# A Mamba, attention and feed-forward chain on one core: windows written out, or run in hardware loops

## The chip, the cores and the metric

The kernel runs on one core of a Trainium2 chip. Its metric is the device time in microseconds of one execution. A core has five instruction streams, each in its own order: TensorE (PE, matrix multiplications, with weight loads PEld beside them), VectorE (DVE), ScalarE (ACT), GpSimd (POOL) and SyncE (SP, which here only issues DMAs). They keep each other in step with semaphores.

## The reference

Inputs are 16 sequences of 256 tokens with 128 channels, in float32. Four sublayers are applied, each as `x = x + f(layernorm(x))`:

```python
x = x + mamba(layernorm(x))      # selective scan, 256 channels, 16 states
x = x + ffn(layernorm(x))        # two layers of local attention + GELU feed-forward
x = x + power_attn(layernorm(x)) # 16 heads of 8, |q.k|^2 with gates
x = x + ffn(layernorm(x))        # the same weights as above

# the scan of the first:
h = exp(d_l[:, :, None] * A) * h + (d_l * x_l)[:, :, None] * b_l[:, None, :]
y_l = einsum('ben,bn->be', h, c_l)
# one of the two layers of ffn:
q, k, v = split(shift_token(x) @ wqkv, 3)
q, k = rotary_xpos(l2norm(q) * qs, l2norm(k) * ksc)
x = x + local_attention(q, k, v) @ wo
h = layernorm(shift_token(x)) * lg + lb
a, g = split(h @ w1 + b1, 2)
x = x + (a * gelu(g)) @ w2 + b2
```

## The kernel before, in words

X holds all 16 sequences for the whole run, 128 tokens to a partition block. The work of one sequence is cut into small named steps, and each step belongs to one engine and to one of three stages. The engines work in windows: in window k an engine does its steps of stage 0 for sequence k, those of stage 1 for sequence k-1 and those of stage 2 for sequence k-2, in one fixed order that a list gives (`M_ORDER`, `F_ORDER`, `P_ORDER`). So three sequences are in flight, and there are 18 windows for 16 sequences. Three kinds of window exist: M for the Mamba sublayer, F for the attention and feed-forward layers, P for the power attention. M and P are run by `run_windows`. F is run by `run_layers`, which lets the two layers of one call follow each other without a pause: 2 x 16 sequences, 34 windows; there are two calls.

Each engine has one semaphore for each stage, and every step raises it by one when it ends. A step waits, by `wait_ge(semaphore, value)`, for the steps it needs, and for the last readers of the buffer that it overwrites. The value is worked out from the sequence's number and the step's place in the list:

```python
def __call__(self, i, step):
    return (i + (AHEAD - 1)) * len(self.steps) + (self.index[step] + 1)
```

Buffers have two halves, chosen by the window's parity. In the kernel before, k is a Python number, so every value is a constant and every address is fixed.

The steps of F that are named below: qk0 and qk1 project to queries and keys (line 623), sq0 squares them on ScalarE (722), ss0 sums (814), cl0 clips (819), lr0 and rn0 take logarithm and exponential of it (731, 736), kn0 multiplies (824), qa, qb and qs turn by the rotary table on VectorE, GpSimd and VectorE (830, 898, 837), T10 and T11 transpose (638), Te00 and Te11 copy that out (742), xT transposes the next sequence (615), hT copies that out (809), s00 gives scores (648, 653), pT111 transposes weights (666), z2 adds to Z (887), zc takes the next sequence from Z (804). The digit 0 or 1 is the half of the sequence. ve, rv and hn normalize (910, 913, 875). In M, bx (502) multiplies into PSUM and h (509) is the scan over it, eight of each for each sequence.

SyncE loads constants and x at the start, four sets of weights between layers, and stores the result at the end.

Of the kernel before, what the change touches and what calls it, by code (L numbers as in the profile page):

```python
# [82 lines left out]
def run_windows(eng, stages, step, count):  # L83


    n = 1 + max(stages.stage.values())

    def window(k, parity, live):
        for s in stages.order:
            lag = stages.stage[s]  # L90
            if lag in live:
                step(s, k - lag, (parity - lag) % 2)

    for k in range(1, count + n):
        window(k, k % 2, [lag for lag in range(n) if 1 <= k - lag <= count])

# [48 lines left out]
def run_layers(eng, stages, step, count):  # L148


    n = 1 + max(stages.stage.values())
    assert n == 3 and count % 2 == 0

    def window(k, parity, live, layer_of):
        for s in stages.order:
            lag = stages.stage[s]
            if lag in live:
                layer = layer_of(lag)
                step(s, layer, k - lag - layer * count, (parity - lag) % 2)

    for k in range(1, 2 * count + n):
        window(k, k % 2, [lag for lag in range(n) if 1 <= k - lag <= 2 * count], lambda lag: int(k - lag > count))


def build(nc, ins, out):
    with ExitStack() as ctx:
# [1027 lines left out]
        @block.tensor  # L1194
        def _(pe):
            credit(pe, pe_m, pe_f, pe_p)
            pe.wait_ge(loaded, 16 * NC)
            run_windows(pe, pe_m, lambda s, i, b: m_pe(pe, s, i, b), NSEQ)
            for call in range(CALLS):
                if call:  # L1200
                    run_windows(pe, pe_p, lambda s, i, b: p_pe(pe, s, i, b), NSEQ)
                run_layers(pe, pe_f, lambda s, layer, at, b: f_pe(pe, s, (2 * call + layer) * NSEQ + at, b,
                                                                  2 * call + layer + 1), NSEQ)

        @block.scalar
        def _(act):
            credit(act, act_m, act_f, act_p)
            act.wait_ge(loaded, 16 * NC)
            act.wait_ge(const_set, 11)
            nc.scalar.activation(m_A[:], mw["A_log"][:], ACT.Exp).then_inc(const_set, 1)  # L1210
            act.wait_ge(ln_z, NSEQ)
            run_windows(act, act_m, lambda s, i, b: m_act(act, s, i, b, i), NSEQ)
            for call in range(CALLS):
                if call:
                    act.wait_ge(zeroed, 2)
                    nc.scalar.preload_act_table_set("natural_log_exp_and_others")
                    run_windows(act, act_p, lambda s, i, b: p_act(act, s, i, b), NSEQ)
                nc.scalar.preload_act_table_set("natural_log_exp_and_others")
                run_layers(act, act_f, lambda s, layer, at, b: f_act(act, s, (2 * call + layer) * NSEQ + at, b), NSEQ)

        @block.vector
        def _(dve):
            credit(dve, dve_m, dve_f, dve_p)
            ln_dve(dve, 0, (x_loaded, 16 * NSEQ))
            dve.wait_ge(loaded, 16 * NC)
            dve.wait_ge(const_set, 12)
            nc.vector.tensor_scalar(m_A[:], m_A[:], -1.0, None, ALU.mult).then_inc(const_set, 1)
            nc.vector.tensor_tensor(m_inc[:], m_taps[:], mw["in_w"][:].unsqueeze(1).broadcast_to([P, CONV, E]),
                                    ALU.mult).then_inc(const_set, 1)
            nc.vector.memset(m_u[DD:DD + 1, :], 1.0).then_inc(const_set, 1)  # L1230
            run_windows(dve, dve_m, lambda s, i, b: m_dve(dve, s, i, b, i), NSEQ)
            ln_dve(dve, 1, dve_m.at(NSEQ, "x"))
            for call in range(CALLS):
                if call:
                    run_windows(dve, dve_p, lambda s, i, b: p_dve(dve, s, i, b, i), NSEQ)
                    ln_dve(dve, 3, pool_p.at(NSEQ, "x"))
                dve.wait_ge(ln_z, (2 + 2 * call) * NSEQ)
                run_layers(dve, dve_f, lambda s, layer, at, b: f_dve(dve, s, (2 * call + layer) * NSEQ + at, b, at,
                                                                     2 * call + layer + 1), NSEQ)

                dve.wait_ge(*dve_f.at((call + 1) * 2 * NSEQ, "z2"))
                for half_ in range(LN_PARTS):
                    q = slice(half_ * LN_PART, (half_ + 1) * LN_PART)
                    nc.vector.tensor_tensor(X[:, q, :], X[:, q, :], Z[:, q, :], ALU.add).then_inc(x_done, LN_PART)
                if call == 0:
                    ln_dve(dve, 2, (x_done, NSEQ))
# [129 lines left out]
```

## Time and profile before

| | us |
|---|---|
| median of three timed runs | 3154.61 (3153.85 to 3155.85) |
| the profiled execution, its own time | 3154.61 |
| its span in the profile | 3152.8 |
| TensorE busy | 2699.7 (86% of the span) |
| TensorE weight loads busy | 1825.4 (58%) |
| VectorE busy | 2472.1 (78%) |
| ScalarE busy | 2254.9 (72%) |
| GpSimd busy | 1352.2 (43%) |
| granted TensorE clock, mean | 0.954 of full speed |

Times are from one execution recorded by the hardware profiler. A share of busy time is a mean over stages that differ, so the table does not say which engine sets the time. Register, branch and semaphore instructions have no rows in the profile; what they take is seen only as a gap between the rows of an engine. An engine's rows may overlap a little, as one instruction's start is laid over the end of the one before.

### The profile page before, as it was taken

Reading aid. Unit: us, or ns where it says so; the run is one execution under the profiler, and the core shown is the slowest. Engines: PE = TensorE matmul, PEld = TensorE weight load, DVE = VectorE, ACT = ScalarE, POOL = GpSimd, SP = SyncE. Lnnn points to the kernel's source line nnn. Section 1 sums busy time; section 2 is a strip of 40 time slices with the busy share of each in tenths; the row PEclk is TensorE's granted clock in tenths of the full one; section 3 lists DMA queues with packets and bytes.
Section 4 is the critical chain, followed back from the end, with each engine's and each line's share of the span. In section 5 each row is a group of like instructions: output and inputs, shape, how many; then the busy total and the mean of one; then the engine's idle time right before and its main releaser. Section 6 shows DMA issues by size and latency. Waiting matters only on the chain. (4 is left out here: it accounts for less than half of the span.)

```text
span 3152.8 us, 55672 instructions
## 1 busy us (share of the span) xinstructions
PE 2699.7 (86%) x18784; PEld 1825.4 (58%) x18784; DVE 2472.1 (78%) x3831; ACT 2254.9 (72%) x5987; POOL 1352.2 (43%) x1073
## 2 busy tenths in 40 slices
PE   4888888579999999999669999995799999999996
PEld 2444444246666666666447777774566666666664
DVE  6999999767777777777468888887677777777773
ACT  4888888357767677677459999994577766777673
POOL 4666666535545455454310000001445544455452
PEclk9999999789999999999879999997899999999997
DMA  3000000000000000000000000000000000000000
GB/s 88 1 1 1 1 1 1 1 1 2 1 1 1 12 12 1 2 1 1 23 1 2 2 1 2 1 2 1 1 1 1 1 1 12 12 1 1 1 1 27
DMA packets 17237, 17.75 MB, mean 6 GB/s; under 512 B 3997, under 2 KB 14942, under 8 KB 16862
## 3 DMA queue, kind: packets, MB, share of 16 engines
q1 hardware_dynamic: 16958, 14.19, 1.5%
q8 instruction: 155, 2.54, 0.3%
q14 instruction: 124, 1.02, 0.1%
HBM read 12.09 MB, written 2.10 MB: 5 GB/s over the span
## 5 line engine op out<-in xcount | busy, mean ns | idle before, releaser
L906 POOL TENSOR_TENSOR f_p<-f_p,f_rs 128x512 f32<-128x512 f32 (+1 forms) x256 | 320.9, 1253 | 735.9 <-DVE f_rs L855 735.9
L751 ACT ACTIVATE f_p<-pair,f_nm 128x128 f32<-128x128 f32 (+1 forms) x1024 | 389.0, 392 | 192.5 <-DVE f_nm L844 191.7
L898 POOL TENSOR_TENSOR f_qb<-f_kn,f_tab 128x512 f32<-128x512 f32 x256 | 444.2, 1756 | 173.5 <-DVE f_kn L824 173.5
L547 POOL TENSOR_TENSOR m_hc<-m_h,m_c 128x512 f32<-128x512 f32 x256 | 328.5, 1304 | 170.9 <-DVE m_h L509 169.7
L509 DVE TENSOR_TENSOR_SCAN m_h<-m_a,pair 128x1024 f32<-128x1024 f32 x128 | 292.1, 2282 | 2.9
L705 PE MATMUL bank<-f_hnT,f_w 128*128 128x256 f32 (+1 forms) x768 | 214.0, 402 | 80.9 <-DVE f_u L881 77.7
L623 PE MATMUL pair<-f_wqkv,f_hT 128*128 128x512 f32 x512 | 256.9, 625 | 9.8 <-DVE f_kn L824 7.9
L814 DVE TENSOR_REDUCE f_ss<-f_sq 128x16 f32<-128x1024 f32 x128 | 155.2, 1212 | 139.5 <-ACT f_sq L722 139.5
L407 PE MATMUL bank<-m_hc,ident 128*128 128x512 f32 x512 | 258.5, 651 | 4.7 <-POOL m_hc L547 4.7
L666 PE MATMUL pair<-ident,f_p 128*128 128x128 f32 x1536 | 245.8, 283 | 16.6 <-POOL f_p L906 6.9
L1160 POOL TENSOR_TENSOR X<-X,p_y 128x256 f32<-128x256 f32 x16 | 11.7, 730 | 567.6 <-DVE p_y L1154 567.6
L830 DVE TENSOR_TENSOR f_qa<-f_kn,f_tab 128x1024 f32<-128x1024 f32 x128 | 240.3, 1877 | 0.2
L465 ACT ACTIVATE m_a<-m_delta,m_A 128x255 f32<-128x255 f32 x512 | 216.0, 495 | 25.1 <-DVE m_h L509 24.0
L680 PEld LDWEIGHTS pair<-f_pT,f_v 128*64 128x64 f32 x3072 | 149.7, 136 | 141.6 <-issue 139.0
L844 DVE TENSOR_REDUCE f_nm<-pair 128x4 f32<-128x512 f32 (+1 forms) x256 | 208.6, 815 | 12.2 <-PE pair L653 10.1
L837 DVE TENSOR_TENSOR f_qa<-f_qa,f_qb 128x1024 f32<-128x1024 f32 x128 | 185.1, 1446 | 41.0 <-POOL f_qb L898 41.0
L653 PE MATMUL pair<-f_kT,f_qT 64*128 64x128 f32 (+1 forms) x2048 | 212.9, 327 | 0.0
L751 ACT ACTIVATION_READ_ACCUMULATOR f_p<-pair,f_nm 128x1 f32 x1024 | 207.8, 203 | 0.0
L705 PEld LDWEIGHTS bank<-f_hnT,f_w 128*128 128x128 f32 (+1 forms) x768 | 123.7, 181 | 139.5 <-DVE f_u L881 106.4
L638 PE MATMUL bank<-ident,f_qa 128*128 128x128 f32 x1024 | 162.8, 282 | 48.2 <-DVE f_qa L837 40.7
L680 PE MATMUL pair<-f_pT,f_v 128*64 128x128 f32 (+1 forms) x3072 | 197.9, 264 | 5.8 <-DVE f_pT L849 4.0
L666 PEld LDWEIGHTS pair<-ident,f_p 128*128 128x128 f32 x1536 | 169.1, 142 | 57.0 <-POOL f_p L906 33.2
(181 smaller groups left out, 6563.5 us busy)
## 6 DMA issues: line engine op xcount, KB each, us to landing
f_wqkv<-in_f_wqkv SPq DMA_DIRECT2D x4, 768.0 KB, 4.0
X<-in_x SPq DMA_DIRECT2D x16, 128.0 KB, 2.6
out_x<-X SPq DMA_DIRECT2D x16, 128.0 KB, 2.0
f_w<-in_f_w SPq DMA_DIRECT2D x4, 341.0 KB, 3.4
f_wo<-in_f_wo SPq DMA_DIRECT2D x4, 256.0 KB, 2.7
sel<-in_sel SPq DMA_DIRECT2D x1, 768.0 KB
f_w<-in_f_w SPq DMA_DIRECT2D x4, 192.0 KB, 3.2
p_wqk<-in_p_wqk SPq DMA_DIRECT2D x1, 512.0 KB
```

What stands on the lines that cost most here:

```text
L407: mm = nc.tensor.matmul(bank[1][:], ident[:], m_hc[:, g % 4, n].rearrange("p c l -> p (c l)"), start=g == 0 and n == 0, stop=g == NG - 1 a ...
L465: op = nc.scalar.activation(m_a[:, g % 2, n, c, 1:L], m_delta[:, b, c, 1:L], ACT.Exp, scale=m_A[:, c, g * GN + n:g * GN + n + 1])
L509: op = nc.vector.tensor_tensor_scan(m_h[:, g % 2].rearrange(flat), m_a[:, g % 2].rearrange(flat), pair[2][:], 0.0, ALU.mult, ALU.add)
L547: op = nc.gpsimd.tensor_tensor(m_hc[:, g % 4, n], m_h[:, g % 2, n], m_c[:, g % 2, n].unsqueeze(1).broadcast_to([P, EC, L]), ALU.mult)
L623: mm = nc.tensor.matmul(half(pair[0], n), f_hT[:, t * P:t * P + P], fw["wqkv"][:, n * 512:n * 512 + 512], start=True, stop=True)
L666: mm = nc.tensor.transpose(PT_PS[:, j * P:j * P + P], f_p[:, t, j, y * P:y * P + P], ident[:])
L680: mm = nc.tensor.matmul(OT_F[DH * e:DH * e + DH, c, q0:q1], f_v[:, b, y, h, :], w, start=y == 1 or t == 0, stop=y == 0, skip_group_check=True)
L705: mm = nc.tensor.matmul(bank[1][0:HR[c], n * L:n * L + L], fw["w1"][:, x * HID + c * P:x * HID + c * P + HR[c]], f_hnT[:], start=True, sto ...
L751: op = nc.scalar.activation(f_p[:, t, j, k0:k1], SC[:, j, k0:k1], ACT.Exp, bias=f_nm[:, t, j:j + 1], accum_out=f_sm[:, t, j:j + 1])
L830: op = nc.vector.tensor_tensor(f_qa[:, t].rearrange("p (x h) d -> p x h d", x=2), f_kn[:, t].rearrange("p (x h) d -> p x h d", x=2), f_tab ...
L898: op = nc.gpsimd.tensor_tensor(f_qb[:, t, :, o].rearrange("p (x h) d -> p x h d", x=2), f_kn[:, t, :, 32 - 32 * e:64 - 32 * e].rearrange(" ...
L906: op = nc.gpsimd.tensor_tensor(f_p[:, t, :, k0:k1], f_p[:, t, :, k0:k1], f_rs[:, t, :].unsqueeze(2).broadcast_to([P, 4, k1 - k0]), ALU.mult)
```

## The change

The two functions that run the windows put the steady windows into a hardware loop of two windows per iteration, one for each parity. The first and the last windows, and in F the two windows in which both layers are in flight, stay written out. In the loops the window's number is an expression of the loop's counter, held in a register of each engine. So the values waited for and the addresses of the sequence in X and Z become expressions too. The steps, their order and their buffers stay as they are.

```diff
-    for k in range(1, count + n):
-        window(k, k % 2, [lag for lag in range(n) if 1 <= k - lag <= count])
-
+    odd = (count - n + 1) % 2
+    for k in range(1, n + odd):
+        window(k, k % 2, range(min(k, n)))
+    with eng.Fori(0, (count - n + 1) // 2) as p:
+        for b in range(2):
+            window(2 * p + (n + odd + b), (n + odd + b) % 2, range(n))
+    for k in range(count + 1, count + n):
+        window(k, k % 2, range(k - count, n))
...
-    for k in range(1, 2 * count + n):
-        window(k, k % 2, [lag for lag in range(n) if 1 <= k - lag <= 2 * count], lambda lag: int(k - lag > count))
+    for k in (1, 2):
+        window(k, k % 2, range(k), lambda lag: 0)
+    for layer in range(2):
+        with eng.Fori(0, (count - 2) // 2) as p:
+            for b in (1, 0):
+                window(2 * p + (layer * count + 4 - b), b, range(n), lambda lag: layer)
+        if layer == 0:
+            for k in (count + 1, count + 2):
+                window(k, k % 2, range(n), lambda lag: int(k - lag > count))
+    for k in (2 * count + 1, 2 * count + 2):
+        window(k, k % 2, range(k - 2 * count, n), lambda lag: 1)
```

With count = 16 and n = 3 each loop has 7 iterations. There are six loops: one for M, one for P, and two in each call of F.

What this does to the built program is shown in three places. In brackets stands what a row waits for; f_pe_0 is TensorE's semaphore for stage 0 of F. Of several waits in one row, the last is held by the instruction itself and the others stand in a separate wait instruction ahead of it, which has no row here.

ScalarE, before, in a window of F: the last piece of the weights of one sequence (f_p), then sq0, the copy of f_oT, lr0 and rn0.

```order
L751 ACTIVATE f_p,f_sm<-pair,f_nm 128x128 x3
L722 ACTIVATE f_sq<-pair 128x1024 [waits f_dve_0,f_pe_0]
L766 ACTIVATE f_oT<-pair 128x512 [waits f_pe_2]
L731 ACTIVATE f_lr<-f_cs 128x16 [waits f_dve_0]
L736 ACTIVATE f_rn<-f_lr 128x16 [waits f_dve_0,f_act_0]
L751 ACTIVATE f_p,f_sm<-pair,f_nm 128x192 [waits f_dve_1,f_pe_2]
```

The same place after, at the start of the loop's body. REGISTER_ALU is one sum in a register, ISA several of them in one instruction.

```order
L169 ISA
L735 ISA [waits f_pe_0]
L736 ACTIVATE f_sq<-pair 128x1024 [waits f_dve_0]
L778 ISA
L779 ISA [waits f_pe_2]
L780 ACTIVATE f_oT<-pair 128x512 [waits f_pe_2]
L744 ISA
L745 ACTIVATE f_lr<-f_cs 128x16 [waits f_dve_0]
L748 ISA
L749 REGISTER_ALU [waits f_act_0]
L750 ACTIVATE f_rn<-f_lr 128x16 [waits f_dve_0]
```

The order of the steps is the same. sq0 (f_sq) held its wait for f_pe_0 itself; now that wait stands on the ISA row ahead, and the row of sq0 holds the wait for f_dve_0. rn0 (f_rn) held its wait for lr0, f_act_0; now a register instruction has it.

VectorE, before, in M: a copy into m_u, then bx, which writes `pair`, h, the scan that writes `m_h`, and the next bx and h.

```order
L484 COPY m_u<-bank 64x256 [waits m_pe_0]
L502 TENSOR_TENSOR pair<-m_dx,pair 128x1024 [waits m_dve_1,m_pool_1,m_pe_1]
L509 SCALAR_TENSOR_TENSOR m_h<-m_a,pair 128x1024 [waits m_pool_2,m_act_2,m_dve_1]
L502 TENSOR_TENSOR pair<-m_dx,pair 128x1024 [waits m_dve_1,m_pool_1,m_pe_1]
L509 SCALAR_TENSOR_TENSOR m_h<-m_a,pair 128x1024 [waits m_pool_2,m_act_2,m_dve_2]
```

The same place after, up to the second bx:

```order
L498 COPY m_u<-bank 64x256 [waits m_pe_0]
L513 REGISTER_ALU
L515 REGISTER_ALU [waits m_pool_1,m_pe_1]
L516 TENSOR_TENSOR pair<-m_dx,pair 128x1024 [waits m_dve_1]
L519 REGISTER_ALU
L520 REGISTER_ALU [waits m_dve_1]
L521 REGISTER_ALU [waits m_act_2]
L523 SCALAR_TENSOR_TENSOR m_h<-m_a,pair 128x1024 [waits m_pool_2]
L513 REGISTER_ALU
L515 REGISTER_ALU [waits m_pool_1,m_pe_1]
L516 TENSOR_TENSOR pair<-m_dx,pair 128x1024 [waits m_dve_1]
```

h held its wait for bx (m_dve_1) itself, and now the first of two rows ahead of it has that wait. bx had its wait for the h before it (m_dve_1) in the separate wait, and now holds it itself.

ScalarE, before, at the boundary between two windows of F where the loop's body ends:

```order
L742 ACTIVATE f_qT<-bank 128x4x128 [waits f_pe_1,f_pe_0]
L742 ACTIVATE f_kT<-bank 128x4x128 [waits f_pe_1,f_pe_0]
L758 ACTIVATE f_pT<-pair 128x4x64 [waits f_pe_2,f_pe_1]
L751 ACTIVATE f_p,f_sm<-pair,f_nm 128x128 [waits f_dve_1,f_pe_1]
L751 ACTIVATE f_p,f_sm<-pair,f_nm 128x128 x3
L722 ACTIVATE f_sq<-pair 128x1024 [waits f_dve_0,f_pe_0]
```

After, the end of the first loop of F:

```order
L756 ACTIVATE f_kT<-bank 128x4x128 [waits f_pe_1,f_pe_0]
L769 REGISTER_ALU
L772 ACTIVATE f_pT<-pair 128x4x64 [waits f_pe_2,f_pe_1]
L761 REGISTER_ALU
L765 ACTIVATE f_p,f_sm<-pair,f_nm 128x128 [waits f_dve_1,f_pe_1]
L765 ACTIVATE f_p,f_sm<-pair,f_nm 128x128 x3
L169 REGISTER_ALU
L169 COMPARE_AND_BRANCH
```

A sum for the counter and a compare-and-branch have come in, and the next instruction is the first of the body, many rows back in the program.

## Rows read from the trace of the kernel before

**Rows 1.** Busy time of each engine in three stretches, one for each kind of window (columns in the first line)
```profile
core 0: us, PE busy (x) PEld busy (x) DVE busy (x) ACT busy (x) POOL busy (x), PEclk, DMA share, GB/s
...
300.00:500.00 200.00, 169.41 (x609) 89.73 (x609) 193.32 (x154) 165.27 (x342) 137.00 (x118) 0.92 0.00 1
...
900.00:1100.00 200.00, 183.21 (x1348) 124.85 (x1349) 153.74 (x261) 138.48 (x408) 101.32 (x77) 1.00 0.02 5
...
1700.00:1900.00 200.00, 190.60 (x1807) 152.86 (x1804) 174.78 (x307) 193.83 (x489) 3.66 (x5) 1.00 0.01 2
```

**Rows 2.** One line each of M, P, F: ns min/median/max, first and last start
```profile
L523 DVE TENSOR_TENSOR X<-m_xx,bank x16: 394/394/421, 95.2 to 597.2; 128x256 f32<-128x256 f32 x16
...
L1160 POOL TENSOR_TENSOR X<-X,p_y x16: 722/730/737, 1662.1 to 2169.0; 128x256 f32<-128x256 f32 x16
...
L887 DVE TENSOR_TENSOR Z<-f_zb,bank x32: 420/420/422, 2272.5 to 3139.7; 128x256 f32<-128x256 f32 x32
```

**Rows 3.** Timeline of one F window: start us, us; in brackets idle before, releaser
```profile
2685.90 1.22 DVE L824 TENSOR_TENSOR f_kn<-pair,f_rn 128x1024 f32<-128x1024 f32 x1
...
2690.78 1.66 DVE L837 TENSOR_TENSOR f_qa<-f_qa,f_qb 128x1024 f32<-128x1024 f32 x1 [0.44 <-POOL f_qb L898]
...
2702.03 0.17 DVE L819 TENSOR_SCALAR f_cs<-f_ss 128x16 f32<-128x16 f32 x1
...
2702.98 1.22 DVE L824 TENSOR_TENSOR f_kn<-pair,f_rn 128x1024 f32<-128x1024 f32 x1
...
2684.47 0.60 ACT L742 ACTIVATE f_qT<-bank 128x512 f32<-128x512 f32 x1
...
2685.41 0.21 ACT L731 ACTIVATE f_lr<-f_cs 128x16 f32<-128x16 f32 x1
2685.66 0.21 ACT L736 ACTIVATE f_rn<-f_lr 128x16 f32<-128x16 f32 x1
...
2695.36 0.60 ACT L742 ACTIVATE f_kT<-bank 128x512 f32<-128x512 f32 x1 [1.58 <-PE bank L638]
...
2699.71 1.02 ACT L722 ACTIVATE f_sq<-pair 128x1024 f32<-128x1024 f32 x1
...
2702.23 0.22 ACT L731 ACTIVATE f_lr<-f_cs 128x16 f32<-128x16 f32 x1 [1.01 <-DVE f_cs L819]
2702.48 0.22 ACT L736 ACTIVATE f_rn<-f_lr 128x16 f32<-128x16 f32 x1
...
2687.21 3.46 POOL L898 TENSOR_TENSOR f_qb<-f_kn,f_tab 128x512 f32<-128x512 f32 x2 [1.04 <-DVE f_kn L824]
...
2692.49 0.66 PE L638 MATMUL bank<-ident,f_qa 128*128 128x128 f32 x4 [0.38 <-DVE f_qa L837]
...
2696.10 0.41 PE L615 MATMUL bank<-ident,f_zc 128*128 128x128 f32 x2 [0.34 <-ACT f_kT L742]
```

**Rows 4.** Timeline of VectorE in M: bx (L502) and h (L509)
```profile
300.30 1.22 DVE L502 TENSOR_TENSOR pair<-m_dx,pair 128x1024 f32<-128x1024 f32 x1
301.55 2.29 DVE L509 TENSOR_TENSOR_SCAN m_h<-m_a,pair 128x1024 f32<-128x1024 f32 x1
...
305.32 2.29 DVE L509 TENSOR_TENSOR_SCAN m_h<-m_a,pair 128x1024 f32<-128x1024 f32 x1
307.74 1.23 DVE L502 TENSOR_TENSOR pair<-m_dx,pair 128x1024 f32<-128x1024 f32 x1
```

**Rows 5.** Timeline of ScalarE in P, its longest gap of a window
```profile
1876.75 1.57 ACT L1047 ACTIVATE p_e<-pair,p_hgT 128x256 f32<-128x256 f32 x4 [0.51 <-PE pair L979]
```

**Rows 6.** DMA: instruction queues (packets, MB, share of 16 engines), and one issue (us to landing)
```profile
q8 instruction: 155, 2.54, 0.3%
q14 instruction: 124, 1.02, 0.1%
...
out_x<-X SPq DMA_DIRECT2D x16, 128.0 KB, 2.0
```

**Rows 7.** Timeline of VectorE in F, where one window ends and the next begins
```profile
2694.92 0.42 DVE L887 TENSOR_TENSOR Z<-f_zb,bank 128x256 f32<-128x256 f32 x1 [1.61 <-PE bank L712]
2695.26 0.28 DVE L804 TENSOR_SCALAR f_zc<-Z 128x256 f32<-128x256 f32 x1
```

## The prediction, made before the changed kernel ran

> **What bounds the kernel now.** I read three views: the busy time by stretches, to see which engine fills each stage; one row per stage that repeats once per sequence, for the length of a window; and the instructions of each engine in order of time, for what ends each gap.
>
> The stretches [rows 1] show three stages. In the first (Mamba-like, 300 to 500 us) VectorE is busy 193.32 of 200 us. In the attention with windows plus feed-forward (900 to 1100 us, F below, and all its four passes look alike) TensorE is busy 183.21 of 200, VectorE 153.74, ScalarE 138.48: none is full. In the power attention (1700 to 1900 us, P below) ScalarE is busy 193.83. Window lengths [rows 2]: the first stage, M, (597.2 - 95.2) / 15 = 33.5 us; P (2169.0 - 1662.1) / 15 = 33.8; F (3139.7 - 2272.5) / 31 = 28.0. There are 18 windows of M, 18 of P and 34 for each of two calls of F. The loops take 14, 14 and 4 x 14 = 56 of them, 84 in all, in 7 + 7 + 28 = 42 iterations of two windows; the rest stays written out.
>
> F is the largest part (56 x 28.0 = 1568 us in loops) and is held by a ring of hand-overs, not by one engine: qk0 (TensorE), sq0 (ScalarE), ss0 and cl0 (VectorE), lr0 and rn0 (ScalarE), kn0 (VectorE), the statistics and hn, lr1 and rn1, kn1, qb1 (GpSimd), qs1, T10, T11, Te11 and back by xT to qk0. The hand-overs of it that [rows 3] show start 0.03 to 0.14 us after what they wait for has ended (kn0 stands behind one short reduction). So a delay at one hand-over stays in the window's length.
>
> **What the change does to the instructions.** No engine instruction is removed, added or moved against its neighbours. What changes is how they wait. Before, every value waited for is a constant: an instruction that has several waits holds one itself, and the others stand in a separate wait ahead of it. In the loops the value depends on the loop's counter, so one or more register instructions stand ahead of nearly every instruction, and the waits are spread over them in the order of the code. The wait written first, which is the one that really comes late in most steps, now sits on a register instruction, and the last written (mostly a buffer long free) on the instruction itself.
>
> **The price of a wait's place.** [rows 4] has both kinds on VectorE. bx ends at 300.30 + 1.22 = 301.52 and h, which holds that wait itself, starts at 301.55: 0.03 us. h ends at 305.32 + 2.29 = 307.61 and bx, for which the wait stands ahead, starts at 307.74: 0.13. The same elsewhere [rows 3]: rn0 holds its wait itself, 2702.45 to 2702.48, 0.03; T10 2692.44 to 2692.49, 0.05; against qs1 behind GpSimd 2690.67 to 2690.78, 0.11, and xT behind Te11 2695.96 to 2696.10, 0.14. So taking the late wait off the instruction costs 0.10 us, and putting it on gives 0.08 to 0.10.
>
> The register instruction that runs once its wait is over has no row. Below it is bounded by 0 (it does what the separate wait does, plus one sum), above by 0.14, the longest whole hand-over through a separate wait. I take 0.05, half of the 0.10 that a separate wait costs, since those 0.10 hold both such an instruction and the issue of the one behind it. Register instructions ahead of the late wait cost nothing: the sequencer has run them while the engine works on the previous instruction (bx 1.2 us, h 2.3 us).
>
> **F, for each window.** Late wait moved off the instruction, with one register instruction: sq0, cl0, rn0, Te00, rn1, qb1 and T10, 7 x 0.15 = 1.05 us. kn0 and kn1 go that way in one window of the two: 2 x 0.15 / 2 = 0.15. Te11, lr0, lr1 and the ve and rv of GpSimd keep their late wait: 0. qs1 and xT get theirs onto the instruction: -0.08 - 0.09 = -0.17. hT now has two register instructions behind its wait for xT, but qk0 does not start until TensorE is through s00 and pT111 anyway, so I price it at 0; uncovered it would be 0.2. Sum 1.03 us; 56 x 1.03 = 58 us. With register instructions at 0: 0.7 + 0.1 - 0.17 = 0.63, 35 us; with 0.14 each: 7 x 0.24 + 0.24 + 0.2 - 0.17 = 1.95, 109 us.
>
> **M, for each window.** VectorE is the bound, so only its own gaps count. Five times h follows bx directly; its wait for bx now stands on the first of two register instructions: 5 x (0.10 + 2 x 0.05) = 1.0 us. Three times bx follows h directly, and now holds that wait itself: -3 x 0.10. Where another instruction stands between, it covers the rest. Sum 0.7 us, 14 x 0.7 = 10 us (3 us with register instructions at 0, 22 us at 0.14).
>
> **P.** ScalarE runs nearly without gaps and its groups of four are longer than their register instructions. What is left is a late wait on the broadcast, 0.51 us before p_e [rows 5], and ln behind exp: 2 x 0.15 x 14 = 4 us (3 to 7).
>
> **The back-edges.** Each iteration adds two sequencer instructions (count and branch) and one long register instruction on each engine: 3 x 0.05 = 0.15 us, of which TensorE's lie beside its wait for Te11. I put 0.1 x 42 = 4 us (0 to 10).
> "Advanced Engine Details and Errata" of the Trainium skill, section Control Flow Timing, puts a compare-and-branch at about 108 ns; by that this term would be 42 x 0.2 = 8 us. No row here shows a branch.
>
> **Sum.** The profiled execution took 3154.6 us (span 3152.8), the same as the median of the three timed runs. 3154.6 + 58 + 10 + 4 + 4 = 3231 us. Its own range from the bounds: 35 + 3 + 3 + 0 = 41 gives 3196, and 109 + 22 + 7 + 10 = 148 gives 3303.
>
> **Rivals.**
>
> *Refetch at each back-edge.* Before, the program is read once and straight ahead: 155 packets of 2.54 MB and 124 of 1.02 MB [rows 6]. A backward branch may find its target gone, and then the sequencer stands still until a transfer lands; the shortest landing that the profile shows is 2.0 us [rows 6]. At the boundary VectorE issues Z (z2) at 2694.92, and zc follows at 2695.26, xT at 2696.10 [rows 7]. With 2.0 us after 2694.92, zc ends at 2697.2 and xT starts 1.15 us later; TensorE's own stall lies beside it, ScalarE's adds some 0.45 before sq0. 28 x 1.6 = 45 us in F; in M the 2.29 us of the last h hide it; in P, where the last group on ScalarE lasts about 1.5 us, 7 x 0.5 = 4. Time 3231 + 49 = 3280. For it: the fetched 3.56 MB in 279 packets are large blocks of 8 to 16 KB, and a body of P is long. Against it: nothing shows how much stays resident, and two windows of F are short on every engine but TensorE.
> "Runtime: NRT & Kernel Launch" of the Trainium skill, section Instruction fetch mechanics, says that a taken branch whose target is outside the current two blocks forces a fetch before execution goes on; by that the rival would decide. The trace agrees only that fetching goes in such blocks.
>
> *The ring has room.* TensorE is at 92% in F, and if the window's length were set by its own stream, the hand-overs would be absorbed by waits it has anyway (0.38 before T10, 0.34 before xT). Then only M's 3 to 10 us are left, less what P gives: 3158. Against it: the gaps before T10 and xT are themselves ends of the ring.
>
> *Faster.* If the sequencer runs a waiting register instruction as quickly as the engine's own wait, the 0.10 us falls away and only the gains remain: 0.17 x 56 = 10 in F, 0.3 x 14 = 4 in M, 3141 us. It decides from the point at which a wait on a register instruction costs under 0.02 us. Against it: 0.11 to 0.14 us at all three separate waits above. The saved instruction traffic gives nothing, 0.3% and 0.1% of the DMA engines [rows 6].
>
> **How the numbers follow.** Forecast 0.62, refetch 0.22, room 0.09, faster 0.07. The range takes the forecast's own bounds and the refetch, and is drawn out at both ends: 3170 to 3370. It leaves out the two rivals below and a register price beyond the bounds. Within 0.2% (about 6 us, what a measurement can tell from no change) 0.08, faster 0.06, slower 0.86.
>
> **What would show it.** In the profile after: F windows of about 29.0 us instead of 28.0, even among themselves, rn0 0.15 to 0.2 us behind lr0, T10 0.2 behind qs1, and qs1 and xT closer than before; in M, h about 0.23 behind bx and bx 0.03 behind h; busy times as before. An instruction DMA far above 3.56 MB and a gap of 1 to 2 us at every second window would show the refetch; far below it, that bodies stay resident. It is wrong if F windows stay at 28.0, or if register instructions cost more than 0.14 us, so that short instructions (cs, rs, lr) are no longer covered.

## The result, and the profile after

The kernel with loops takes 3254.4 us (median of four runs, 3251.8 to 3260.8), against 3154.2 of the kernel before on the same chip: 1.0321 times as long, 95% interval [1.0303, 1.0338]. It is 100 us slower. The forecast was 3231, in a range of 3170 to 3370.

The page of the kernel after, busy us with the share of the span, and the instruction queues (packets, MB, share):

```profile
span 3254.3 us, 63725 instructions
PE 2733.6 (84%) x18784; PEld 1833.6 (56%) x18784; DVE 2491.6 (77%) x3831; ACT 2250.4 (69%) x5987; POOL 1345.4 (41%) x1073
...
q14 instruction: 102, 0.83, 0.1%
q8 instruction: 39, 0.64, 0.1%
```

Its busy time by stretches (columns: stretch, its length, busy us and instructions of TensorE, its weight loads, VectorE, ScalarE, GpSimd, then the granted clock, the DMA share and GB/s):

```profile
300.00:500.00 200.00, 165.91 (x611) 88.73 (x610) 185.21 (x147) 160.90 (x328) 131.58 (x116) 0.94 0.00 0
900.00:1100.00 200.00, 180.56 (x1314) 121.51 (x1312) 152.41 (x258) 136.40 (x403) 98.82 (x77) 1.00 0.01 4
1700.00:1900.00 200.00, 177.01 (x1579) 139.17 (x1577) 155.19 (x275) 174.87 (x436) 3.62 (x5) 0.96 0.00 1
```

The engines do the same work: 18784 matmuls, 3831 and 5987 instructions, and busy times within 1.3% of before. What grew is idle time, and not evenly. Beside [rows 1], the engine that fills M, VectorE, went from 193.32 busy us to 185.21; ScalarE in P from 193.83 to 174.87; in F TensorE went only from 183.21 to 180.56. So P, the stage for which 4 us had been forecast, lost most.

The rows that repeat once per sequence put numbers on it (ns min/median/max, first and last start), answering [rows 2]:

```profile
L537 DVE TENSOR_TENSOR X<-m_xx,bank x16: 394/395/420, 96.1 to 610.7; 128x256 f32 x14, 128x256 f32<-128x256 f32 x2
...
L1174 POOL TENSOR_TENSOR X<-X,p_y x16: 721/725/730, 1694.8 to 2251.9; 128x256 f32 x14, 128x256 f32<-128x256 f32 x2
...
L901 DVE TENSOR_TENSOR Z<-f_zb,bank x64: 420/422/422, 715.7 to 3241.2; 128x256 f32 x56, 128x256 f32<-128x256 f32 x8
```

M lasts 610.7 - 96.1 = 514.6 us from its first to its last sequence, 12.6 more than before (597.2 - 95.2). P lasts 557.2, 50.3 more than the 506.9 of before. The starts of the two calls of F (715.67 to 1601.48, and 2357.39 to 3241.23) make 885.8 and 883.8, against 867.6 and 867.3: 34.7 more. Together 97.6 of the 101.5 by which the span grew.

The distances between neighbouring sequences show two different losses. In F, z2 follows z2 after 28.63 and 28.84 us in turn, instead of 28.07: every window is longer by 0.56, and every second one, at the loop's back-edge (the jump from the end of the body to its start), by 0.21 more. (Those are the first layers; in the second layers it is 0.35 and 0.25 more.) The two windows between the layers, which stay written out, have 29.42 and 28.06, against 29.50 and 28.07 before. In P, x follows x after 34.60, 41.77, 34.62, 43.55, 34.61, 40.94, 34.62, 43.38, 34.62, 40.75, 34.62, 43.64: the windows inside an iteration are 0.25 longer than the 34.35 of before, but those across a back-edge that is taken are 6 to 9 us longer, 46.3 us in six of them.

*The hand-overs in F and M.* Timeline of the kernel after, some rows of VectorE, ScalarE, GpSimd and TensorE (start us, us; in brackets idle before and releaser), to be laid beside [rows 3, 4]:

```profile
303.96 2.29 DVE L523 TENSOR_TENSOR_SCAN m_h<-m_a,pair 128x1024 f32<-128x1024 f32 x1 [0.22 <-DVE pair L516]
...
311.96 2.29 DVE L523 TENSOR_TENSOR_SCAN m_h<-m_a,pair 128x1024 f32<-128x1024 f32 x1 [0.21 <-DVE pair L516]
314.28 1.23 DVE L516 TENSOR_TENSOR pair<-m_dx,pair 128x1024 f32<-128x1024 f32 x1
...
924.21 0.21 ACT L745 ACTIVATE f_lr<-f_cs 128x16 f32<-128x16 f32 x1 [1.10 <-DVE f_cs L833]
924.53 0.22 ACT L750 ACTIVATE f_rn<-f_lr 128x16 f32<-128x16 f32 x1
...
936.32 1.23 DVE L838 TENSOR_TENSOR f_kn<-pair,f_rn 128x1024 f32<-128x1024 f32 x1 [0.18 <-ACT f_rn L750]
937.71 3.48 POOL L912 TENSOR_TENSOR f_qb<-f_kn,f_tab 128x512 f32<-128x512 f32 x2 [1.16 <-DVE f_kn L838]
...
1027.29 1.73 DVE L851 TENSOR_TENSOR f_qa<-f_qa,f_qb 128x1024 f32<-128x1024 f32 x1 [0.45 <-POOL f_qb L912]
1029.15 0.65 PE L652 MATMUL bank<-ident,f_qa 128*128 128x128 f32 x4 [0.54 <-DVE f_qa L851]
...
1003.33 0.60 ACT L756 ACTIVATE f_kT<-bank 128x512 f32<-128x512 f32 x1 [1.51 <-PE bank L652]
1003.99 0.44 PE L629 MATMUL bank<-ident,f_zc 128*128 128x128 f32 x2 [0.25 <-ACT f_kT L756]
...
1031.95 0.60 ACT L756 ACTIVATE f_kT<-bank 128x512 f32<-128x512 f32 x1 [1.51 <-PE bank L652]
1032.24 0.29 DVE L818 TENSOR_SCALAR f_zc<-Z 128x256 f32 x1 [0.22 <-issue]
1032.68 0.43 PE L629 MATMUL bank<-ident,f_zc 128*128 128x128 f32 x2 [0.33 <-ACT f_kT L756]
```

lr0 ends at 924.42 and rn0 starts at 924.53: 0.11 us where it was 0.03. qs1 ends at 1029.02 and T10 starts at 1029.15: 0.13 where it was 0.05. kn1 ends at 937.55 and qb1 starts at 937.71: 0.16 where it was 0.09. Each hand-over whose late wait was moved off its instruction grew by 0.07 to 0.08. xT, whose late wait came onto its instruction, takes two values in turn. Inside an iteration it starts 0.06 behind Te11 (1003.93 to 1003.99), where it was 0.14. At a back-edge it has 0.13, but there it has to wait for zc, which ends at 1032.53. In M, h now starts 0.21 to 0.22 after bx, with two register instructions between them, and bx 0.03 after h (311.96 + 2.29 = 314.25 to 314.28).

The register instructions do have rows, on the engines' sequencers (the q behind the name), and so had the separate waits of before, which were said to have none: the semaphore instruction ahead of rn0 (L735) takes 17 ns there. In the kernel after:

```profile
L749 ACTq ALU_OP  x112: 35/35/35, 694.6 to 3181.4; - x112
L749 ACTq EVENT_SEMAPHORE  x16: 17/17/17, 637.7 to 2778.3; - x16
...
L832 DVEq ALU_OP  x112: 40/40/40, 694.1 to 3180.4; - x112
L832 DVEq EVENT_SEMAPHORE  x16: 21/21/21, 636.3 to 2775.4; - x16
...
L169 DVEq FUSED_REGOPS  x28: 85/85/85, 681.9 to 3133.8; - x28
...
L169 PEldq COMPARE_BRANCH  x28: 76/215/225, 744.3 to 3190.9; - x28
L169 DVEq COMPARE_BRANCH  x28: 50/56/63, 744.4 to 3191.0; - x28
L169 ACTq COMPARE_BRANCH  x28: 40/45/45, 747.7 to 3193.8; - x28
```

One sum takes 35 to 40 ns, several in one instruction 85 on VectorE (the loop's own, L169), the semaphore instruction that stands there in written-out windows 17 to 21. The compare-and-branch takes 40 to 63 ns on ScalarE and VectorE and mostly 215 on TensorE.

*The back-edges of P.* The same timeline around 1805 to 1826 us, ScalarE and then VectorE; x of GpSimd starts at 1805.76 and 1849.31:

```profile
1807.27 1.02 ACT L1068 ACTIVATE p_a<-pair 128x1024 f32<-128x1024 f32 x1 [2.51 <-DVE p_pT L1154]
1825.57 1.70 ACT L1076 ACTIVATE p_p<-p_s,p_rm 128x256 f32<-128x256 f32 x4 [2.52 <-DVE p_rm L1148]
...
1806.36 0.69 DVE L1154 COPY p_pT<-pair 128x512 f32<-128x512 f32 x1
1810.31 1.23 DVE L1138 SCALAR_TENSOR_TENSOR p_s<-p_a,p_e 128x1024 f32<-128x1024 f32 x1 [3.26 <-ACT p_xT L1034]
1821.97 1.23 DVE L1138 SCALAR_TENSOR_TENSOR p_s<-p_a,p_e 128x1024 f32<-128x1024 f32 x1 [2.72 <-issue]
1825.28 0.18 DVE L1148 RECIPROCAL p_rm<-p_m 128x4 f32<-128x4 f32 x1
```

Both engines stand still for 2.5 to 3.3 us, more than once in an iteration, where [rows 5] had 0.51 as the longest gap of a window. For VectorE's last gap (2.72, "issue") the profile finds nothing that it waited for; in the others one engine waits for the other, as when ScalarE's p_p at 1825.57 follows the end of VectorE's p_rm (L1148, 1825.46) by 0.11 us. That is how it would look if the sequencers waited for their own code and handed the delay on. And in the trace P is the only stage in which instruction packets of 8 KB keep coming, ten for each iteration of two windows.

### The profile page after: what moved, and what is told of

It is laid out like the page before. It is cut to its first block and busy times, and to the rows that moved or that the text cites. A ratio compares the mean times of both kernels' runs of the same rounds, so it can differ in the third digit from the quotient of the medians.

```text
span 3254.3 us, 63725 instructions
## 1 busy us (share of the span) xinstructions
PE 2733.6 (84%) x18784; PEld 1833.6 (56%) x18784; DVE 2491.6 (77%) x3831; ACT 2250.4 (69%) x5987; POOL 1345.4 (41%) x1073
## 5 line engine op out<-in xcount | busy, mean ns | idle before, releaser
L1174 POOL TENSOR_TENSOR X<-X,p_y 128x256 f32 (+1 forms) x16 | 11.6, 726 | 618.7 <-DVE p_y L1168 618.7
L844 DVE TENSOR_TENSOR f_qa<-f_kn,f_tab 128x1024 f32<-128x1024 f32 x128 | 249.4, 1948 | 0.2
L1001 PE MATMUL pair<-p_kT,p_qT 128*128 128x256 f32 (+1 forms) x1024 | 199.0, 338 | 15.1 <-ACT p_a L1068 15.1
L1076 ACT ACTIVATE p_p<-p_s,p_rm 128x256 f32<-128x256 f32 (+1 forms) x512 | 191.5, 458 | 21.8 <-DVE p_rm L1148 16.0
```

Source lines behind the costliest of these rows:

```text
L844: op = nc.vector.tensor_tensor(f_qa[:, t].rearrange("p (x h) d -> p x h d", x=2), f_kn[:, t].rearrange("p (x h) d -> p x h d", x=2), f_tab ...
```

## The experiments

Nine kernels were run, each beside the kernel before. Windows, packets and places below are those of each run's own profile.

### 1. P written out

```diff
-def run_windows(eng, stages, step, count):
+def run_windows(eng, stages, step, count, loop=True):
+    if not loop:
+        for k in range(1, count + n):
+            window(k, k % 2, [lag for lag in range(n) if 1 <= k - lag <= count])
+        return
...
-                    run_windows(act, act_p, lambda s, i, b: p_act(act, s, i, b), NSEQ)
+                    run_windows(act, act_p, lambda s, i, b: p_act(act, s, i, b), NSEQ, loop=False)
```

The same on all four engines.

> The P windows are written out again on all engines; M and F stay in loops. Theory (refetch in P): in the changed kernel the P windows took 557.1 us from first to last x against 506.9, and its sixth-sevenths sits at the six taken back-edges, so the time falls by about 50 us, to 3204, instruction traffic to about 1.5 MB of program read once, and x in P comes every 34.35 us throughout. Rival (the price is spread over the waits in every window of P): the same time, since the loop as a whole is removed, but then the gaps of the changed kernel would not sit at the boundaries; the two are told apart by the next two runs.

3205.9 us (1.0166 times before, [1.0149, 1.0183]), x in P 34.37 us apart throughout. So P's loop costs 49 us (3254.4 - 3205.9), and what the rest costs does not depend on it: M lasts 515.0 us here, F 884.2 and 883.7.

### 2 and 3. P written out on one engine only

The diff of run 1 on ScalarE alone, then on VectorE alone.

> Only ScalarE's P windows are written out; VectorE, TensorE and GpSimd keep the loop. Refetch theory: ScalarE's body of 301 instructions and VectorE's of 300 are both too long to stay resident, each engine stalls for itself, partly one behind the other; with ScalarE's stall gone about half of the 50 us goes, 3230 (3215 to 3245), and about half of the extra instruction packets (60 of 8 KB) go. Rival (one engine's stall hides the other's whole): 3250 if VectorE's is the longer, 3204 if ScalarE's is.

> Only VectorE's P windows are written out. Refetch theory: as for ScalarE, about half goes, 3230 (3215 to 3245), with about 30 fewer instruction packets of 8 KB. Rival (one stall hides the other): 3204 or 3250, the opposite of the run with ScalarE written out.

With ScalarE written out 3231.2 us (1.0250 [1.0233, 1.0267]); with VectorE written out 3222.4 (1.0219 [1.0202, 1.0236]). The windows across back-edges are 38.2 to 39.5 us in the first and 36.8 to 38.4 in the second: 25.8 us are left in six back-edges when only VectorE loops, 18.8 when only ScalarE does. Together 44.6, close to the 46.3 of both. Each engine has its own stall, and in this pair the two nearly add up. That each waits for the other's results would explain it, but is not shown; runs 6 and 8 give other sizes for one engine alone.

### 4. A longer loop in F

Four windows of F per iteration, three iterations, the rest written out.

```diff
-        with eng.Fori(0, (count - 2) // 2) as p:
-            for b in (1, 0):
-                window(2 * p + (layer * count + 4 - b), b, range(n), lambda lag: layer)
+        with eng.Fori(0, (count - 2) // 4) as p:
+            for b in (1, 0, -1, -2):
+                window(4 * p + (layer * count + 4 - b), b % 2, range(n), lambda lag: layer)
+        for k in range(layer * count + 3 + (count - 2) // 4 * 4, (layer + 1) * count + 1):
+            window(k, k % 2, range(n), lambda lag: layer)
```

> The body of F's loops holds four windows (326 instructions on ScalarE, 350 on VectorE, against 172 and 180), three iterations for each layer, the two windows left over written out. If the length of a body decides, these no longer stay resident: 2 taken back-edges in each of 4 loops, 8 x about 7.7 us as in P, less 8 x 0.66 us for the windows written out: 3254 + 62 - 5 = 3311 (3290 to 3330), with 10 or so more packets of 8 KB for each of them. If something else in P makes the gaps (its steps, not its length), F's windows stay at 28.7 us and the time falls a little, 3249.

3229.9 us (1.0247 [1.0230, 1.0264]): neither theory has it; the kernel became 25 us faster. The distances tell two things apart. F did get stalls at its taken back-edges, as the long body was to give: 33.6 us instead of 28.9 in the first layer of the first call, 32.6 to 34.3 in the second call, but only 30.1 in the second layer of the first call. And P, of which not a line had changed, lost all of its own: 34.61 and 34.76 us in turn. A theory of length alone gives the stalls of F, but neither the small one of 30.1 us nor the change in P. What did change for P is where its code lies. (The 172 and 326 instructions that the expectation counts for ScalarE leave out the rows that read an accumulator, 16 for each window of F; the trace has 204 and 390.)

### Blocks of 128 instructions

That can be counted. The trace of before has 6293 records of VectorE, 8065 of ScalarE and 1442 of GpSimd, register and semaphore instructions among them: 15,800, and 15,800 / 128 = 123.4, for the 124 packets on q14 [rows 6]. (Six more packets of 8 KB landed before the span began.) So one packet of 8 KB holds 128 instructions of 64 bytes, and in the trace of before a packet lands about every 128 records of VectorE and of ScalarE. It does so near records 63, 191, 319 and so on, so an engine's first record does not stand first in a block: by the landings it has place 66 on ScalarE and 64 on VectorE, give or take a few. Counting on from there, with each loop's body counted once, gives the place of every loop's first instruction in its block, from 0 to 127. Counted from place 0 the rule below would fail: both bodies of P in the kernel after would touch 3 blocks. A body of n instructions at place a touches the blocks up to (a + n - 1) / 128:

```text
kernel                  engine   body  place  blocks  fetched again in P
after                   ScalarE  301    85    4       yes
after                   VectorE  300   115    4       yes
four windows in F       ScalarE  301     0    3       no
four windows in F       VectorE  300    47    3       no
```

In F with four windows, VectorE's body of 350 instructions touches 4 blocks in three of the loops (places 67, 92 and 48) and 3 in one (place 23), ScalarE's of 390 touches 4 in all: the one loop with a small loss, 30.1 us, is the one in which ScalarE alone has 4, and in it 5 packets come for each iteration instead of 10. The loops of M (184 and 218 instructions) and of F with two windows (180 and 204) touch 3 at most wherever they lie. So: three blocks stay, four do not. The number of packets, five for each engine, is that of the body's four blocks and one more. The rule is drawn from these counts, and one of them is tight: ScalarE's body of P in the kernel after reaches its fourth block with two instructions, which is within the error of the places. What bears it out is that runs 5, 6, 7 and 8 were forecast by it.

### 5. The code moved, nothing else

```diff
             act.wait_ge(const_set, 11)
+            for _ in range(128):
+                act.wait_ge(const_set, 1)
```

The same on VectorE. Two such waits, both long met, go into one instruction.

> Nothing is undone: ScalarE and VectorE only get 64 idle semaphore instructions more near the start of their programs, so that all their later code lies 64 instructions further on. Theory A (place in the 8 KB blocks): instructions lie 128 to a block; a loop whose body touches 3 blocks stays resident, one that touches 4 is fetched again in every iteration. Counted from the trace's records, the P body starts at place 85 of a block on ScalarE (301 instructions, 4 blocks) and at place 115 on VectorE (300 instructions, 4 blocks); moved by 64 they start at 21 and 51 and touch 3 each. So the whole 46 us at P's taken back-edges go: 3254 - 46 = 3208 us (3203 to 3213), instances of x in P 34.6 and 34.8 us apart, some 60 instruction packets of 8 KB fewer. Theory B (length alone decides: 300 instructions are too many, 204 are not): no change, 3254. Theory C (the moved code disturbs another loop): slower than 3254.

3215.2 us (1.0194 [1.0178, 1.0209]), 39 us faster than the kernel with loops. Of its page, the instruction queue:

```profile
q14 instruction: 43, 0.35, 0.0%
```

And its stretch of P (columns as above):

```profile
1700.00:1900.00 200.00, 188.71 (x1757) 149.92 (x1755) 173.58 (x303) 192.83 (x481) 4.38 (x6) 1.00 0.00 0
```

59 packets fewer, for six back-edges of ten; ScalarE is back at 192.83 of 200 us; P lasts 512.2 instead of 557.2 us, with 34.73 and 34.80 in turn. The total lies 7 us above the 3208 and 2 above its range, in part because the 64 instructions delay M: its first x comes at 100.4 us instead of 96.1. The rest stays open. Length alone (3254) is out.

### 6. The late wait on the instruction, in F

The other part of the loss. In written-out code the wait written first is held by the instruction; in a loop it is the one written last. A helper writes them accordingly, with the wait that comes late as its first argument, and the steps of F use it:

```diff
+def late(eng, i, *waits):
+    for w in (waits if isinstance(i, int) else reversed(waits)):
+        eng.wait_ge(*w)
...
-                act.wait_ge(*act_f.at(i, f"lr{t}"))
-                act.wait_ge(*(dve_f.at(i, "kn0") if t else dve_f.at(i - 1, "kn1")))
+                late(act, i, act_f.at(i, f"lr{t}"), (dve_f.at(i, "kn0") if t else dve_f.at(i - 1, "kn1")))
...
-                pe.wait_ge(*dve_f.at(i, "zc"))
-                pe.wait_ge(*act_f.at(i - 1, "Te11"))
+                late(pe, i, act_f.at(i - 1, "Te11"), dve_f.at(i, "zc"))
```

> In the steps of F alone, the wait that comes late is written so that the instruction itself holds it: last in the loops, first in the written-out windows. Theory A (a wait moved off the instruction costs 0.08 to 0.10 us, the register instruction behind it nothing): the F window in the loops falls from 28.73 us to 28.1 or below (the written-out window has 28.07, and qs1 and xT keep the gain that loops give them), 56 x 0.6 = 34 us less. The code becomes shorter by it, so the P body on ScalarE now starts at place 59 to 63 of a block and touches 3 blocks, while VectorE's (place 118 to 121, 300 instructions) still touches 4: P loses ScalarE's part as in the run with ScalarE written out, about 22 us. Together 3254 - 34 - 22 = 3198 us (3190 to 3206). Theory B (the register instructions themselves lengthen the window): F stays at 28.6 or more, 3230 us or more.

3203.3 us (1.0154 [1.0139, 1.0170]). F's windows are 28.10 and 28.07 us in turn; its two calls last 865.1 and 867.0 us, 37.5 less than with the waits as they were, and the 0.21 at the back-edge is gone too. The register instructions are all still there: each engine has as many ALU_OP and FUSED_REGOPS rows as in the kernel with loops (2429 and 602 on ScalarE). Only the semaphore instructions changed in number, by -364 on ScalarE and +84 on VectorE and TensorE each. So it is the place of the waits. P has 34.6 and 40.3 to 40.6 in turn: ScalarE's code (place 58, 301 instructions) now touches 3 blocks, VectorE's (place 121, 300) still 4. The rule called that one engine would stall, and the packets agree (71 on q14, 28 more than in run 5). The size it did not: P fell by 13, not by 22, and VectorE's stall alone is worth 5.8 us at a back-edge here, against 4.3 in run 2.

### 7. The late wait on the instruction, everywhere

> The same order of waits in M, F and P, everything else as in the kernel with loops. By the placement of waits: F 56 x 0.6 = 34 us less, M 14 x 0.9 = 12 less (h holds its wait for bx, and no window's hand-over has two register instructions behind it), P 2 to 4 less. By the place in the blocks: the P bodies shrink to 285 and 268 instructions and start at places 57 to 61 and 103 to 106, so 3 blocks each, and the 46 us of P's refetch go. 3254 - 34 - 12 - 3 - 46 = 3159 us (3150 to 3168), within 0.3% of the kernel written out (3154). The rival, that loops cost something of their own in each window (register instructions, branch), says 3175 or more.

3154.4 us (median of 11; 1.0005 [0.9996, 1.0014]): the time of the kernel before. But in that kernel no wait was turned; run 9, which is written out and has late waits held, is the fairer measure of what loops cost. M lasts 501.4 us (502.0 before), F 864.5 and 867.5 (867.6 and 867.3), P 509.4 (506.9). 41 packets on q14, 0.34 MB. Rows of its timeline, VectorE in M and ScalarE in F:

```profile
304.83 2.29 DVE L506 TENSOR_TENSOR_SCAN m_h<-m_a,pair 128x1024 f32<-128x1024 f32 x1
307.15 1.23 DVE L501 TENSOR_TENSOR pair<-m_dx,pair 128x1024 f32<-128x1024 f32 x1
308.41 2.29 DVE L506 TENSOR_TENSOR_SCAN m_h<-m_a,pair 128x1024 f32<-128x1024 f32 x1
...
933.41 0.22 ACT L716 ACTIVATE f_lr<-f_cs 128x16 f32<-128x16 f32 x1 [1.01 <-DVE f_cs L795]
933.66 0.21 ACT L720 ACTIVATE f_rn<-f_lr 128x16 f32<-128x16 f32 x1
```

rn0 is 0.03 us behind lr0, h 0.03 behind bx (307.15 + 1.23 = 308.38 to 308.41), bx 0.03 behind h (304.83 + 2.29 = 307.12 to 307.15). The register instructions are still there, in the same number, ahead of the late wait instead of behind it, and these hand-overs show nothing of them.

### 8. The same kernel, moved by 64 instructions

> The kernel of the run all_late_wait_held, in which no loop is fetched twice, with 64 idle semaphore instructions more near the start of ScalarE's and VectorE's programs, and nothing else. Theory A (3 blocks of 128 instructions stay, 4 do not): the P body of ScalarE, 285 instructions, moves from place 57 to 121 of a block and now touches 4 blocks; VectorE's, 268 instructions, moves from 106 to 42 and still touches 3, and so do all others. So ScalarE alone is fetched again at P's taken back-edges, which cost 20 us in six of them when VectorE was written out (and 23 when only VectorE's was fetched), and the idle instructions cost 4 us once, as in the other run moved by 64. 3154 + 21 + 4 = 3179 us (3170 to 3188), x in P 34.5 and some 38 us apart, about 28 instruction packets of 8 KB more. Theory B (length decides, 285 and 268 are short enough): 3158. The same idle code made the kernel of the change faster by 39 us; here it makes a kernel slower, if A holds.

3174.8 us (1.0062 [1.0043, 1.0080]): 20 us slower by 64 idle instructions that made the kernel of run 5 39 us faster. Its queue of instructions:

```profile
q14 instruction: 71, 0.58, 0.1%
```

30 packets more than in run 7, five for each of six back-edges, as for one engine. ScalarE's body of 285 instructions went from place 56 to 120, from 3 blocks to 4; x in P is 34.45 and 36.5 to 36.8 us apart. Of the 20 us, 11 are P's (520.5 instead of 509.4) and 6 the later start of M (100.4 instead of 94.4). The stall is worth 2.1 us for each back-edge, less than the 3.1 of run 3.

### 9. The kernel before, with six waits turned round

Fully written out, `late` only where the late wait was written second or third:

```diff
-                dve.wait_ge(*dve_f.at(i, f"qa{t}"))
-                dve.wait_ge(*pool_f.at(i, f"qb{t}"))
+                late(dve, i, pool_f.at(i, f"qb{t}"), dve_f.at(i, f"qa{t}"))
...
-                dve.wait_ge(*pe_m.at(i, f"bB{g}"))
-                dve.wait_ge(*pool_m.at(i, "dx"))
-                dve.wait_ge(*m_before(dve_m, i, "h", g, 1))
+                late(dve, i, m_before(dve_m, i, "h", g, 1), pe_m.at(i, f"bB{g}"), pool_m.at(i, "dx"))
```

> The kernel of before, fully written out, with six steps whose late wait is written first, so that the instruction holds it: xT (Te11), qs (the GpSimd result), wo, bx in M (the h before it), and the two in P that wait for ScalarE. If the place of the late wait alone decides, in written-out code too: F 68 windows x (0.09 + 0.08) = 11.6 us less, M 18 x 0.3 = 5.4 less, P 0 to 2: 3154 - 18 = 3136 us (3130 to 3145), a version ahead of both. Rival: in F another chain of the same length takes over (zc ends just before xT could start), then only M's 5 and half of F's: 3143 or more.

3148.1 us (median of 11; 0.9982 [0.9973, 0.9991]). It beats the kernel before and run 7, each by 6 us, not by the 18 that were expected. The rival's number (3143 or more) holds, its parts only in part: F gave 6.8 us, M nothing (502.3 us against 502.0). Its timeline, GpSimd, VectorE, ScalarE and TensorE:

```profile
918.83 3.47 POOL L898 TENSOR_TENSOR f_qb<-f_kn,f_tab 128x512 f32<-128x512 f32 x2 [1.05 <-DVE f_kn L825]
922.33 1.73 DVE L837 TENSOR_TENSOR f_qa<-f_qa,f_qb 128x1024 f32<-128x1024 f32 x1 [0.37 <-POOL f_qb L898]
...
926.98 0.60 ACT L743 ACTIVATE f_kT<-bank 128x512 f32<-128x512 f32 x1 [1.58 <-PE bank L641]
927.63 0.44 PE L618 MATMUL bank<-ident,f_zc 128*128 128x128 f32 x2 [0.25 <-ACT f_kT L743]
...
306.37 2.29 DVE L513 TENSOR_TENSOR_SCAN m_h<-m_a,pair 128x1024 f32<-128x1024 f32 x1
308.69 1.23 DVE L506 TENSOR_TENSOR pair<-m_dx,pair 128x1024 f32<-128x1024 f32 x1
...
317.34 1.23 DVE L506 TENSOR_TENSOR pair<-m_dx,pair 128x1024 f32<-128x1024 f32 x1
318.48 1.96 DVE L485 TENSOR_SCALAR m_xr<-Z,m_rr 128x128 f32<-128x128 f32 x2
```

Each hand-over did gain what it should: qs1 starts 0.03 behind qb1 (before 0.11), xT 0.05 behind Te11 (0.14), bx 0.03 behind h (0.13). F's windows fell from 28.07 to 27.95, by 0.12 of the 0.17. M's stayed at 33.8 and 34.4 in turn, so the 0.3 us per window come back elsewhere. One place can be seen: m_xr takes 1.96 us in this window, beside GpSimd's m_hc, and 0.93 in the same window of before, which VectorE reached only as that one ended. But before, every other window had 1.96 as well, so this is no proof; where M gives the gain back stays open.

Beside run 7 it shows what loops still cost when the waits are placed well in both: 3154.4 - 3148.1 = 6 us, 0.2%, and the two intervals do not meet. P is 3.3 us longer in run 7 (509.4 against 506.1): its windows are 34.45 us and, across a back-edge, 34.72, against 34.33. F is 3.9 us longer in its two calls: 28.10 and 28.07 a window against 27.95. In F, 0.10 of it arises at kn0, which starts 7.00 us behind xT instead of 6.91, and in some windows xT again waits for zc at the back-edge (0.13 behind Te11 instead of 0.05). Run 9 turned the waits of six steps and run 7 those of all, so the two are not equal in every step.

## Why the prediction was right, and where it was wrong

The sign, the range and the main idea were right: the work stays the same, and the place of the late wait costs time in every window. The sum of 76 us fell short of 100 since two of its steps missed, on different sides. That it came within 23 us is in part luck: F was put 23 us too high, which hides half of the 46 us of refetch that the sum left out. Without the refetch, run 5 gives 3215, 16 us below the forecast.

- *What bounds the stages*: right. F answers to hand-overs (0.56 more per window at unchanged busy times), M to VectorE's gaps, and "the ring has room" (3158) is out: run 6 brings F back to the time of before by nothing but the place of waits.
- *The price of a moved wait, 0.10*: measured 0.07 to 0.08 at rn0, T10, qb1 and kn1 (0.11 behind rn1's end, before 0.03).
- *The register instruction behind it, 0.05*: this is the term that failed in F. One register instruction takes 35 to 40 ns, but takes the place of a semaphore instruction of 17 to 21: the moved wait and it together cost 0.07 to 0.08, where 0.15 was forecast. A second one behind the wait does cost: h in M has two, and with the moved wait they make 0.18 to 0.19, near the 0.20 forecast. Seven waits and one for kn at 0.08 make 0.64, less 0.08 for qs1: 0.56 for each window. Measured were 0.56 and 0.77 in turn, 0.67 in the mean, and xT's gain in every second window takes 0.04 off the sum, so some 0.15 us of a window lie at none of these hand-overs. The forecast had 1.03, and its lower bound 0.63. F came to 34.7 us, back-edges included, instead of 58.
- *xT's gain of 0.09*: it came inside the iterations (0.06 instead of 0.14) and not at the back-edges (0.13), where zc itself comes late; the gain of qs1 came as forecast (0.03 to 0.07 instead of 0.11).
- *M, 10 us*: 12.6, the hand-overs as forecast (h 0.21 to 0.22 for 0.23, bx 0.03 for 0.03). Run 7 takes it back in whole.
- *P's waits, 4 us*: right. In run 5, which has them and no refetch, P is 512.2 - 506.9 = 5.3 us longer, back-edges included.
- *The back-edges, 4 us*: right in size for F, 0.21 to 0.35 in 24 that are taken make 6; but run 6 shows that in F it is again the place of waits and no price of the branch. In P run 7 still has 0.27 us at each. The branch has rows now: 40 to 63 ns on ScalarE and VectorE, mostly 215 on TensorE, on either side of the 108 quoted beside the sum.
- *The refetch*: as a rival it was priced at 45 us in F and 4 in P, and given 0.22. The mechanism is real, but in the other stage: nothing in F, 46 us in P. The step that failed is its size and place. It took one transfer of 2.0 us, hidden behind ScalarE's last group, where each engine reads five packets in an iteration and gaps of 2.5 to 3.3 us follow one another; and it had no measure for what stays resident, so it looked at length in general, where the runs show 3 blocks of 128 instructions against 4. The sign that it named was wrong too: instruction traffic far above 3.56 MB. The 60 packets of the refetch are 0.49 MB, and the kernel with loops reads 1.47 MB in all, since bodies that stay are read once. With 46 us in P on it, the forecast's terms, corrected in F (35 with its back-edges) and M (13), and 5 for P's waits give 99 of the 100.

"Runtime: NRT & Kernel Launch" of the Trainium skill, section Instruction fetch mechanics, says that most engines hold 32 KiB of code in two blocks of 16 KiB, and that a branch to a target outside them waits for a transfer. The stall is here, in P. The block is not: the packets of q14 are 0.83 MB / 102 = 8 KB, and F's body of 350 instructions on VectorE stays when it touches 3 of them and not when it touches 4. Three blocks and the one read ahead would be 4 x 8 = 32 KB, in keeping with the size the page gives.

What stays open: why the same stall is worth 2.1 to 6.0 us at a back-edge of P for one engine, where M gives back the gain of run 9, and what the 0.15 us of an F window are. Whether the same bound holds on GpSimd wasn't tried. TensorE has another: its body of P, 1339 rows (723 of its sequencer and weight loads, 616 matmuls), fills over five packets of 16 KB and was read once. The kernel after has 39 packets on q8 and run 1, with six more copies of that body written out, 70: 31 more, for 6 x 1339 / 256 = 31.

## What to carry to other kernels

Rolling this code into hardware loops costs little, 0.2% against the best written-out version here, if two things are looked after: each instruction should itself hold the wait that really comes last, and on ScalarE and VectorE a loop's body should touch no more than three 8 KB blocks, up to 257 instructions wherever it lies and up to 384 if it starts on a block's first place. (These two lengths are worked out from the rule; the longest body seen to stay has 350.) If a stage slows down only at back-edges, count the instruction packets before anything else; code moved by a few dozen idle instructions is a cheap test. And since the place of the waits decides in written-out code too, it can be tried there; run 9 gained 0.2% by it.

## What the hardware showed that was not expected

- Code of VectorE, ScalarE and GpSimd comes in packets of 8 KB, 128 instructions. Here no loop of ScalarE or VectorE that touches 3 such blocks was read again; each one that touches 4 was, with 5 packets for each engine and iteration. In P this took 2.1 to 6.0 us at a back-edge with one engine and 6.1 to 9.0 with both, in F about 1.2 and 3.8 to 5.5.
- 64 idle instructions at the start of a program changed the time by -39 us in one kernel and by +20 in another.
- A wait on the instruction itself passes in 0.03 to 0.06 us (0.09 on GpSimd), on a sequencer instruction ahead of it in 0.11 to 0.16, and with two register instructions behind it in 0.21 to 0.22.
- Run 7 does the work in the 3154 us of before with 0.34 and 0.66 MB of instructions read instead of 1.02 and 2.54.
